# Nine projection groups of the next batch issued between the stages of the present one, their temporaries in other buffers, and one product of the recurrence on VectorE

## The edit

In the recurrence the product z*h of the second half goes from GpSimd to VectorE, and ScalarE computes the tanh ahead of 1 - z. In the batches, groups 0 to 8 of the next batch's 20 are issued in the present batch: 0 to 3 after the attention, 4 and 5 after the output product, 6 after the first product of the shared expert, 7 after its gate and up products, 8 after its next product. Groups 6 and 8 use bank 2. ScalarE copies out groups 0 to 5 and then the odd ones, VectorE 6, 7, 8 and then the even ones. The temporaries that lay in q, k and v are placed in Dm, DT, osb and Pm; the output of the shared expert stays in vv.

```diff
@@ the buffers
-        osq = Carver(at_q)(QT, D)
-        shh = Carver(at_q)(SFP // P, T)
-        ck = Carver(at_q + 8 * T)
-        srg, sru, srd, sgl = ck(T), ck(T), ck(T), ck(2, T)
+        osq = Carver(at_dt)(QT, D)
+        shh = Carver(at_dm)(SFP // P, T)
+        ck = Carver(at_o)
+        srg, sru, srd = ck(T), ck(T), ck(T)
+        sgl = Carver(at_pm)(2, T)
@@ who copies out, and from which bank
+        BY_ACT = (0, 1, 2, 3, 4, 5, 9, 11, 13, 15, 17, 19)
+        BY_DVE = tuple(n for n in range(NPJ) if n not in BY_ACT)
+        PJ_BANK = (0, 1, 0, 1, 0, 1, 2, 1, 2) + tuple(n % 2 for n in range(9, NPJ))
@@ the recurrence, GpSimd
-                    pool.wait_ge(z_B, s1)
-                    g.tensor_tensor(byB[:, :, 1], z_second, h[:, u % 2, 1, :, 1], ALU.mult).then_inc(B_parts, 1)
@@ the recurrence, ScalarE
                     av(z_second, pre3, ACT.Sigmoid).then_inc(z_B, 1)
-                    av(mixB[:, :, 1], pre3, ACT.Sigmoid, scale=-1.0)
                     act.wait_ge(B_sum, s1)
-                    av(byB[:, :, 0], sumB[:, :, 2], ACT.Tanh).then_inc(B_parts, 1)
+                    av(byB[:, :, 0], sumB[:, :, 2], ACT.Tanh)
+                    av(mixB[:, :, 1], pre3, ACT.Sigmoid, scale=-1.0).then_inc(B_parts, 1)
@@ the recurrence, VectorE, between the scan L953 and the closing scan L955
+                    dve.wait_ge(z_B, s1)
+                    v.tensor_tensor(byB[:, :, 1], z_second, h[:, u % 2, 1, :, 1], ALU.mult).then_inc(B_parts, 1)
@@ the batches, TensorE
-                if b:
-                    pe.wait_ge(free_b, b * 2)
-                for n in range(NPJ):
-                    ...
+            for n in range(9):           # batch 0 only
+                if n >= 2:
+                    projected(0, n - 2)
+                if n == 7:
+                    projected(0, 3)
+                project(0, n)
+            for b in range(B):
+                for n in range(9, NPJ):
+                    if n == 9:
+                        projected(b, 7)
+                    elif n == 10:
+                        if b:
+                            pe.wait_ge(srd_a, b)
+                    else:
+                        projected(b, n - 2)
+                    project(b, n)
+                for n in (8, 18, 19):
+                    projected(b, n)
+                if b:
+                    pe.wait_ge(sy_a, b * QT)
@@ after the attention units
+                pe.wait_ge(ex_ok, (b + 1) * NU * 4)
+                for n in range(4):
+                    if n >= 2 and b + 1 < B:
+                        projected(b + 1, n - 2)
+                    project(b + 1, n)
+                if b + 1 < B:
+                    projected(b + 1, 2)
+                    projected(b + 1, 3)
                 pe.wait_ge(on_ok, b + 1)
@@ after the output product
+                project(b + 1, 4)
+                project(b + 1, 5)
                 pe.wait_ge(y_ok, b * KD + KD)
+                if b + 1 < B:
+                    projected(b + 1, 4)
+                    projected(b + 1, 5)
@@ in the shared expert
+                pe.wait_ge(rt_a, b * QT + QT)
+                project(b + 1, 6)
                 pe.wait_ge(sf_a, b * 2 + 2)
                 ...
+                project(b + 1, 7)
                 pe.wait_ge(sh_ok, b * 6 + 6)
-                pe.wait_ge(rt_a, b * QT + QT)
                 ...
                 last.then_inc(srd_pe, 1)
+                if b + 1 < B:
+                    projected(b + 1, 6)
+                project(b + 1, 8)
                 pe.wait_ge(srd_a, b + 1)
```

More of the change, by code:

```diff
@@ L135, in build @@
         rgru = ca(QT, 2 * RANK)
-        at_q = ca.at
         qT = ca(8, T)
@@ L139, in build @@
         vv = ca(QT, D)
+        at_pm = ca.at
         Pm = ca(4, T)
+        at_dm = ca.at
         Dm = ca(2, T)
+        at_dt = ca.at
         DT = ca(2, 2, T)
+        at_o = ca.at
         osb = ca(QT, D)
@@ L274, in build, with evicted @@
         NPJ = 20
+        BY_ACT = (0, 1, 2, 3, 4, 5, 9, 11, 13, 15, 17, 19)
+        BY_DVE = tuple(n for n in range(NPJ) if n not in BY_ACT)
+        PJ_BANK = (0, 1, 0, 1, 0, 1, 2, 1, 2) + tuple(n % 2 for n in range(9, NPJ))
+        def evicted(b, n):
+            who = BY_ACT if n in BY_ACT else BY_DVE
+            return n in BY_ACT, b * len(who) + who.index(n) + 1
         EX_AT = tuple(range(3, GT, 4))
@@ L568, in _, with projected, project @@
             pe.wait_ge(h_kept, T)
-            for b in range(B):
-                if b:
-                    pe.wait_ge(free_b, b * 2)
-                for n in range(NPJ):
-                    if n >= 2:
-                        pe.wait_ge((pj_a, pj_d)[n % 2], b * (NPJ // 2) + n // 2)
+            def projected(b, n):
+                by_act, count = evicted(b, n)
+                pe.wait_ge(pj_a if by_act else pj_d, count)
+            def project(b, n):
+                if b < B:
                     for k in range(KD):
@@ L579, in _ @@
                             l, r = hsT[:, b, k, (n - 16) * P:(n - 15) * P], wT[:, k, 4 * D:5 * D]
-                        last = mmul(K[n % 2][:], l, r, start=k == 0, stop=k == KD - 1)
+                        last = mmul(K[PJ_BANK[n]][:], l, r, start=k == 0, stop=k == KD - 1)
                     last.then_inc(pj_pe, 1)
-                pe.wait_ge(pj_a, b * (NPJ // 2) + NPJ // 2)
-                pe.wait_ge(pj_d, b * (NPJ // 2) + NPJ // 2)
+            for n in range(9):
[18 more added lines that the diff above has]
+                    pe.wait_ge(sy_a, b * QT)
                 def scores(u, w):
@@ L790, in _, with keep_projection @@
                 act.wait_ge(ex_st[u], 16 * NT + 16)
-            for b in range(B):
-                for n in range(0, NPJ, 2):
+            def keep_projection(b, n):
+                if b < B:
                     act.wait_ge(pj_pe, b * NPJ + n + 1)
                     d = qT[:, n, :] if n < 8 else kT[:, n - 8, :] if n < 16 else vv[:, n - 16, :]
-                    if b and n == 16:
+                    if b and n == 17:
                         act.wait_ge(sx_out, b * 16)
-                    av(d, K[0][:], ACT.Copy, scale=DH ** -0.5 if n < 8 else 1.0).then_inc(pj_a, 1)
+                    av(d, K[PJ_BANK[n]][:], ACT.Copy, scale=DH ** -0.5 if n < 8 else 1.0).then_inc(pj_a, 1)
+            for n in range(6):
+                keep_projection(0, n)
+            for b in range(B):
+                for n in range(9, NPJ, 2):
+                    keep_projection(b, n)
                 def exps(u):
@@ L831, in _ @@
                         pT(u - 1)
+                keep_projection(b + 1, 0)
                 act.wait_ge(ms_ok, b + 1)
                 av(rsq[:], msq[:], ACT.Sqrt).then_inc(rs_ok, 1)
+                for n in range(1, 4):
+                    keep_projection(b + 1, n)
                 for i in range(0, QT, 2):
@@ L836, in _ @@
                     cp(oT[:, :, i * P:(i + 1) * P], like(K[i][:], oT[:, :, i * P:(i + 1) * P])).then_inc(oT_a, 1)
+                keep_projection(b + 1, 4)
+                keep_projection(b + 1, 5)
                 if b:
@@ L965, in _, with keep_projection @@
             NCA = NU + 9 + KD * 3
+            def keep_projection(b, n):
+                if b < B:
+                    dve.wait_ge(pj_pe, b * NPJ + n + 1)
+                    d = qT[:, n, :] if n < 8 else kT[:, n - 8, :] if n < 16 else vv[:, n - 16, :]
+                    if b and n == 16:
+                        dve.wait_ge(sx_out, b * 16)
+                    v.tensor_scalar(d, K[PJ_BANK[n]][:], DH ** -0.5 if n < 8 else 1.0, None, ALU.mult).then_inc(pj_d, 1)
+            for n in (6, 7, 8):
+                keep_projection(0, n)
             for b in range(B):
                 lk = Chain(dve, at_dve, b * NCA)
[L968 to L973, removed]
+                for n in range(10, NPJ, 2):
+                    keep_projection(b, n)
                 def neg_max(u, w):
@@ L1044, in _ @@
                         ins.then_inc(y_ok, 1) if k == 3 else lk(ins)
+                keep_projection(b + 1, 6)
                 for m in range(SFP // P):
@@ L1047, in _ @@
                     v.tensor_tensor(shh[:, m, :], sgl[:, m % 2, :], K[6 + m % 2][:], ALU.mult).then_inc(sh_ok, 1)
+                keep_projection(b + 1, 7)
+                keep_projection(b + 1, 8)
                 assert lk.n <= NCA, lk.n
```

## The program it belongs to

```python
def cell(h, x):                      # 512 steps, one after the other
    r = sigmoid(x @ Wir + h @ Whr + b); z = sigmoid(x @ Wiz + h @ Whz + b)
    n = tanh(x @ Win + r * (h @ Whn + b))
    return (1 - z) * n + z * h
q, k, v = (hs @ w.T for w in (wq, wk, wv))
attn = softmax(causal(q1 @ k1.T)) - lmbda * softmax(causal(q2 @ k2.T))
x = x + rms_normed(attn @ v) @ wo.T
y = causal_depthwise_conv(x, cond)   # 4 taps
out = x + moe(y) + shared_expert(y)  # low-rank factors: rank 128
```

## The kernel as it stood

| what | before |
|---|---|
| time, median of 3 runs (lowest to highest) | 3283.63 us (3281.64 to 3285.18) |
| profiled execution: its time, its span | 3279.66 us, 3277.9 us |
| recurrence: first and last start of its closing scan (L955) | 37.1 and 1833.9 us |
| one batch: start of L1022 in the first and the last batch | 1991.7 and 2697.6 us, so 235.3 us each |
| busy share of TensorE, VectorE, ScalarE, GpSimd | 88%, 50%, 34%, 21% |
| TensorE idle before the stages of batch 0: L633, L646, L658, L663, L667 | 12.06, 3.82, 0.69, 1.41, 0.69 us |
| granted TensorE clock, 1834 to 1905 us (projections), 1986 to 2000, 2000 to 2009, 2009 to 2027 us | 1.00, 0.63, 0.63, 1.00 |

### Profiler output for the unedited kernel

One profiled execution on the slowest core, in us unless ns is written; L12 is line 12 of the kernel. 1 busy time (PEld: TensorE's weight loads), 2 busy tenths in 40 slices (PEclk: granted clock), 3 DMA queues, 4 the chain that ended last, 5 costly groups with the idle time before them and its releaser, 6 DMA issues.

```text
span 3277.9 us, 140963 instructions
## 1 busy us (share of the span) xinstructions
PE 2879.1 (88%) x61724; PEld 2168.3 (66%) x61724; DVE 1648.5 (50%) x6826; ACT 1102.0 (34%) x5057; POOL 700.9 (21%) x2811
## 2 busy tenths in 40 slices
PE   7999999999999999999999987987987976599990
PEld 6787787777877878877877544454454443477770
DVE  3565665655655655655656254063163174722225
ACT  2333333333333333333333152151151151033330
POOL 1222222222222222222222100000000000056550
PEclk9999999999999999999999998978978988699995
DMA  5101010010101010100100000000000000198888
GB/s 222 44 22 44 26 41 25 26 44 22 44 26 44 22 44 26 43 23 31 35 22 30 23 1 20 13 1 20 13 1 20 13 1 20 33 320 313 301 266 304
DMA packets 52570, 211.83 MB, mean 65 GB/s; under 512 B 7026, under 2 KB 9106, under 8 KB 49042
## 3 DMA queue, kind: packets, MB, share of 16 engines
q1 hardware_dynamic: 36242, 157.04, 13.4%
q0 software_dynamic: 13440, 41.98, 3.8%
q10 hardware_dynamic: 2304, 4.20, 0.3%
HBM read 146.56 MB, written 56.62 MB: 62 GB/s over the span
## 4 chain that ended last, share of the span: by engine, by line
PE 40%; DVE 30%; issue 11%; ACT 8%; POOL 7%; DMA 4%; POOLq 0%; SPq 0%; DVEq 0%; ACTq 0%
PE banks L494 12%; PE banks L580 8%; DVE arena L935 5%; ACT arena L753 3%; POOL arena L409 3%; ACT arena L760 3%; POOL arena L411 3%; DVE arena L943 3%; DVE arena L955 3%; DVE arena L939 3%; PE banks L706 3%; DVE arena L946 3%; DVE arena L950 2%; PE banks L592 2%; DVE arena L944 2%
## 5 line engine op out<-in xcount | busy, mean ns | idle before, releaser
L494 PE MATMUL banks<-arena 128*4 128x128 f32 x49152 | 1541.4, 273 | 86.6 <-issue 20.8
L494 PEld LDWEIGHTS banks<-arena 128*4 128x4 f32 x49152 | 1227.4, 87 | 369.8 <-DVE arena L955 203.4
L753 ACT ACTIVATE arena<-arena 128x16 f32<-128x16 f32 x512 | 116.2, 227 | 765.7 <-DVE arena L939 765.7
L935 DVE STREAM_TRANSPOSE arena<-banks 128x128 f32<-128x128 f32 x512 | 163.4, 319 | 406.1 <-PE banks L494 406.1
L500 PE MATMUL banks<-arena 128*32 128x128 f32 (+2 forms) x7208 | 338.3, 297 | 19.5 <-issue 11.8
L736 ACT ACTIVATE arena<-banks 128x512 f32<-128x512 f32 (+5 forms) x457 | 194.1, 431 | 372.8 <-PE banks L646 112.7
L580 PE MATMUL banks<-arena 128*128 128x512 f32 x640 | 275.7, 593 | 1.8 <-POOL arena L413 1.4
L407 POOL TENSOR_TENSOR arena<-arena 128x8 f32<-128x8 f32 x512 | 107.9, 211 | 656.4 <-ACT arena L753 642.7
L500 PEld LDWEIGHTS banks<-arena 128*32 128x32 f32 x7208 | 215.4, 111 | 22.8 <-issue 21.0
L580 PEld LDWEIGHTS banks<-arena 128*128 128x128 f32 x640 | 121.3, 190 | 154.0 <-issue 153.1
L955 DVE TENSOR_TENSOR_SCAN arena<-arena 128x16 f32<-128x16 f32 x512 | 98.8, 193 | 221.0 <-POOL arena L411 221.0
(11 more groups left out here) (195 smaller groups left out, 3784.2 us busy)
## 6 DMA issues: line engine op xcount, KB each, us to landing
arena<-comb_d SPq DMA_DIRECT2D x96, 640.0 KB, 6.8
arena<-experts_dram SPq DMA_DIRECT2D x32, 800.0 KB, 6.6
comb_d<-arena SPq DMA_DIRECT2D x32, 640.0 KB, 3.6
arena<-y_d SPq DMA_DIRECT2D x16, 1024.0 KB, 8.2
arena<-attn_w_dram SPq DMA_DIRECT2D x1, 6144.0 KB, 32.9
arena<-x_blocks_dram SPq DMA_DIRECT2D x16, 256.0 KB, 6.6
arena<-x_columns_dram SPq DMA_DIRECT2D x4, 1024.0 KB, 6.0
shx_d<-arena POOLq DMA_DIRECT2D x4, 1024.0 KB, 4.7
```

The source lines that it names most:

```text
L494: last = mmul(group(n, j), h[:, u % 2, k // 2, :, 1].rearrange("p (b q) -> p b q", q=2)[:, :, k % 2], grouped(whh[:, k, n * D:(n + 1) * D] ...
L753: av(sig1[:, :, 2], pre1, ACT.Sigmoid).then_inc(A_in, 1)
L935: v.transpose(turned1[:].rearrange("p f b q -> p f q b"), in_chunks(K[0])).then_inc(turned_1, 1)
```

## Measured

Change in run time: -2.9%.

The changed kernel takes 3186.40 us in the median of four runs (3177.90 to 3190.46); the kernel before takes 3282.64 us in the same comparison (3276.88 to 3285.18). The ratio is 0.9706, with a 95% interval from 0.968 to 0.9732: 96 us less. The profiled execution took 3190.46 us, the longest of the four, with a span of 3188.7 us, 89.2 us under the span before.

A forecast was written before the change was run, and what follows sets the result against it. The prediction took the recurrence's closed loop, its closing scan waiting for GpSimd, and TensorE in the batches as the limits. Savings of 36 us and 62 us sum to 98 us, giving 3186 us, range 3158 to 3214 us.

The forecast's parts named there:

- The batches, forecast 62 us: Batches: early projection groups fill TensorE's idle time and keep its clock up, 20 to 21 us per batch, 62 us for three.
- two new waits: Batches, moved projection groups: two waits for a copy are new, 0.7 us each.
- The clock: Batches, transposes and first output group: clock stays near 1.00 instead of 0.63, giving back about 3 us.
- The recurrence, forecast 36 us: Recurrence, second half of each step: closing scan starts some 0.07 us sooner in all 512 steps, 36 us.
- Slower by VectorE's load: Recurrence: four VectorE operations in a row delay the closing scan 0.2 us, costing 100 us, about 3322 us; slower: chance 0.02.
- Behind the batches: Stages after the batches: no stage changes.

## Looking back

### Why the prediction was right, and which term of it was too large

**The main cause.** The kernel became 96 us faster, most of it because TensorE, which sets the pace in the batches, no longer stands still there waiting for VectorE and ScalarE: its waits behind the first batch's attention fell from 19.5 to 2.3 us. Nine of the next batch's projection groups are now issued ahead of those waits. A smaller part is the recurrence, whose last operation in each of 512 steps starts 0.05 us sooner since VectorE computes z*h. With only the batches' part of the change the kernel was 65.1 us faster (ratio 0.9786), with only the recurrence's part 23.4 us (0.9925), and the two ratios multiply to 0.9713 beside 0.9706 for the whole change.

**The batches, forecast 62 us, were right.** The forecast said that 31 us of projections leave each of three batches' own stretch but that only the idle time they fill, 19 us, less two new waits of 0.7 us, can be saved, and that 3 us come back by a clock that stays up. The trace shows 17.2 us of waits gone per batch (19.5 to 2.3 us in batch 0), 4.1 us by the clock, and 20.7 us per batch between the same points of two batches, 62.2 us for three. Some 3.6 us went back in the projections and the attention of the later batches. The size is less sure than its digits: kernels whose batches were unchanged took 235.3, 234.1 and 232.3 us per batch in their traces, the two with the moved groups 214.6 and 214.0 us, so the three batches gave 53 to 64 us, depending on the pair.

**The clock was a real but small term.** Behind the 12.06 us in which TensorE stood still, its granted clock was 0.63 of full speed over the next stretch, a mix of the two levels, 1.2 and 2.4 GHz; in the changed kernel it is 1.00. With three groups of useless products in that wait and nothing moved, the clock stayed at 1.00 through the transposes and into the output product, the transposes took 1.97 us instead of 3.67 us, and the kernel took 3268.0 us beside 3274.6 us (4 to 18 us less by the interval). Up to the next batch's projections that came to 2.8 us a batch on average, near the 3 us that the forecast gave the clock. The Trainium skill, "TensorE: Matmul & The Clock Gate", section "What's actually happening", says that throttling is the default state and that activity releases it; that run agrees, since only activity was added. What carries the 62 us is the waiting that was filled: if the clock were all, the useless products would have given as much, and they gave at most 18 us.

**The recurrence, forecast 36 us, gave 23 to 25 us: the mis-sized term.** The mechanism was right: the scan that closes the second half of each step waited for GpSimd's product and started 0.53 us after ScalarE's sigmoid, and it is on the loop that sets each step. The forecast put the scan at 0.46 us, 0.07 us sooner. It starts at 0.48 to 0.49 us, and a step became 45 ns shorter (closing scans over 1773.6 us instead of 1796.8 us). The error is in ScalarE's last instruction. The tanh, which waits for its sum, starts 0.13 us after the sigmoid, as forecast; 1 - z was thought to issue 0.10 us behind it and issued 0.12 us behind it, at 0.25 us, and ended at 0.44 us. VectorE's product was finished 0.03 us before that.

**The new order of ScalarE was no help.** The forecast took its times as they stood and did not ask what the old order would give. With the product on VectorE and ScalarE's order left alone the recurrence took 1759.3 us, 37.5 us less than before, where both together gave 25.4 us less in a kernel that is otherwise the same. In the old order 1 - z was issued 0.12 us after the sigmoid, before the tanh's sum was ready; the tanh followed at 0.21 us, and the scan started at 0.45 us instead of 0.48 to 0.49 us.

**Slower by VectorE's load.** The strongest way to a slower kernel that the forecast named was that four operations in a row on VectorE delay the scan by 0.2 us. It did not come: VectorE's product ran from 973.31 to 973.48 us while ScalarE was still busy, and nothing waited for it.

**Behind the batches** nothing was forecast to change. From the last batch's reciprocal to the end it took 580.3 us before and 578.0 us after; in the traces of the four other kernels, which are alike there, it took between 577.1 and 582.4 us.

**The total is closer than its terms.** The forecast's sum was 98 us and the medians differ by 96 us, although the recurrence gave 11 to 13 us less than its term. The two profiled executions differ by only 89.2 us, since the one before ran 3 us under its median and the changed one 4 us over; and the parts tried alone gave 88.5 us together by their medians and 94 us by their ratios. That the sum came within 2 us is partly luck.

### What to carry to other kernels

Moving work of the bottleneck engine into its own waits saves the waits' length, not the work's: count the idle microseconds in the stretch, subtract each new wait (0.7 to 0.8 us here), and take the moved work as given. In a loop of many short steps, list the end of each operand of the instruction that closes the loop, each with its hand-over; 0.02 us a step was a third of this forecast's term. Put an instruction that is ready ahead of one that must still wait, as long as it ends in time: here, pulling the waiting one forward cost 12.1 us over 512 steps.

### What the runs showed of the hardware

- From the end of one instruction to the start of the one that waits for it on another engine it took 0.08 us from ScalarE to GpSimd (the sigmoid ends at 1000.61 us, the product starts at 1000.69 us), from GpSimd to VectorE 0.03 us, and from ScalarE to VectorE 0.03 to 0.04 us. The Trainium skill, "Advanced Engine Details and Errata", section "Network/Comms", puts the reading of a semaphore at 50 to 100 ns; GpSimd's 0.08 us agrees, and VectorE's 0.03 to 0.04 us, with everything in it, are shorter; the measurement decides.
- The same product of 128x8 elements took 0.17 us on VectorE and 0.21 us on GpSimd, and it started 0.05 us sooner after ScalarE's sigmoid; together 0.09 us a step, of which 0.08 us show in the scan's start with ScalarE's order left as it was (0.53 us down to 0.45 us).
- With the idle stretch filled the granted clock stayed at 1.00 there, but in the first batch it was 0.81 from 2009 to 2027 us, over the end of the output product and the router. It also fell inside the attention of every kernel: over 75 to 85 us of the first batch's attention its mean was 0.80 to 0.91 in the six traces. In the kernel before TensorE waited there 13 times for VectorE, 12.8 us in all and 2.1 us at the longest.
